# Rank biases set early, modulation in the gate's product, x of layer 0 in halves, weights announced in two steps

### What does this kernel compute?

```
# layer 0
c   = layernorm(cond) * gamma + beta
h   = gelu(c @ W1 + bias1)
w   = h @ W2 + bias2                       # split in a1, b1, a2, b2, each 256 x 8 per batch entry
mid = gelu(x @ base_down + (x @ a2) @ b2.T)
out = mid @ base_up.T + (mid @ b1) @ a1.T
x   = x + (x + out)
# layer 1
gate_logits = concat(mean over all, head + proprio, wrist + proprio) @ gate_w + gate_b
scale, shift = split(silu(cond) @ time_w + time_b)
gate_scores = softmax(gate_logits * (1 + scale) + shift)   # top 2 of 4 experts
y = sum over the 2 experts of weight * mask * (gelu(x @ ew1 + eb1) @ ew2 + eb2)
x = x + y + gelu(x @ sw1 + sb1) @ sw2 + sb2
```

### What does the change do?

- `rank_bias`: in stage 0 the bias of the whole b side (256 columns) is put into PSUM with a start, behind the a side's bias; in stage 1 one pair of 512 columns sets the bias of the a and b side at once, in the place of `spin(2)` between `rank_side_b(0, 0)` and `fold(0, 0, 0)`. The rows then accumulate on top, and `s_lra`, `s_lrb` are raised by their last row. One `spin(2)` becomes `spin(1)`.
- The modulation's products are added over k on DVE and go into `to_sum`, beside the gate's sums; the gate's product with ones has 24 columns instead of 8, and `route_logits` adds the bias and 1 (two DVE operations more there). `MOD_PS`'s own product, `s_modprod`, `s_modps` and `s_mod` are gone.
- `x_half` and the low part of layer 0 work in halves k, each with its own count (`s_x0hi`, `s_x0lo`). `s_xhi` and `s_xlo` count only layer 1's.
- `effective` raises `s_effhi` after the high part and `s_eff` after the low part. `mid_high` waits for them apart: for lt = 0 it goes over k, for lt = 1 first over the high parts, then over the low ones. `mid_low` goes over k outside and lt inside.
- The orders: PE runs `mid_low(0)` before `mid_high(1)` and `mid_low(1)` before `fold(0, 1, 1)`; DVE takes block 1's low part before `effective(0, 0, 1)`, and `mid_split(2)` behind `effective(1, 0, 1)`; SP issues x 3 before its wait for `s_hc` and so before base 1.

```diff
@@ SP
             load_w2(1, 2)
+            load_x(3)
             sp.wait_ge(s_hc, 1)
             load_base(1)
-            load_x(3)
@@ ACT
             def x_half(blk):
                 act.wait_ge(s_x[blk], 16)
-                a.activation(x_hi[:, blk, :, :], x[:, blk, :, :], ACT.Identity).then_inc(s_xhi, 1)
+                for k in range(KT):
+                    a.activation(x_hi[:, blk, k, :], x[:, blk, k, :],
+                                 ACT.Identity).then_inc(s_x0hi, 1)
@@ DVE
-                ALU.mult).then_inc(s_modprod, 1)
-            dve.wait_ge(s_modps, 1)
...
+                ALU.mult))
+            step(v.tensor_tensor(mod_sum, mod_prod[:, :, 0, :], mod_prod[:, :, 1, :], ALU.add))
...
-                step(v.tensor_copy(eff_hi[stage][:, b, :, n], eff[:, b, :, :]))
+                v.tensor_copy(eff_hi[stage][:, b, :, n], eff[:, b, :, :]).then_inc(s_effhi, 1)
+                dve.wait_ge(s_effhi, at)
...
+            def x0_rest(blk):
+                for k in range(KT):
+                    dve.wait_ge(s_x0hi, blk * KT + k + 1)
+                    v.tensor_tensor(x_lo[:, blk, k, :], x[:, blk, k, :],
+                                    x_hi[:, blk, k, :].bitcast(fp32),
+                                    ALU.subtract).then_inc(s_x0lo, 1)
...
             effective(0, 0, 0)
             effective(0, 1, 0)
-            x_rest(0, 0)
+            x0_rest(0)
+            x0_rest(1)
             effective(0, 0, 1)
-            x_rest(1, 0)
             effective(0, 1, 1)
             mid_split(0)
-            x_rest(2, 0)
+            x0_rest(2)
             mid_split(1)
-            x_rest(3, 0)
-            mid_split(2)
+            x0_rest(3)
             effective(1, 0, 0)
             effective(1, 0, 1)
+            mid_split(2)
             effective(1, 1, 0)
             effective(1, 1, 1)
...
             def route_logits():
                 dve.wait_ge(s_gate, 1)
+                step(v.tensor_tensor(mod[:, :, :], MOD_PS.rearrange("p (b n) -> p b n", b=B),
+                                     par[:, C_GBIAS + E:C_GBIAS + 3 * E].unsqueeze(1)
+                                     .to_broadcast([P, B, 2 * E]), ALU.add))
+                step(v.tensor_scalar(mod[:, :, 0:E], mod[:, :, 0:E], 1.0, None, ALU.add))
@@ PE
+                if c == 1 and stage == 0:
+                    pe.wait_ge(s_auxlo, 1)
+                    rank_bias(LRA_PS[0], P, D, False)
+                    last = rank_bias(LRB_PS[0], P + D, D, True)
                 if c == 1:
...
+                    last.then_inc(s_lra, 1)
...
-                rank_bias(dst, P + (2 * stage + 1) * D + lh * P, P).then_inc(s_lrb, 1)
+                last.then_inc(s_lrb, 1)
...
             rank_side_a(0, 0)
-            spin(2)
+            spin(1)
             rank_side_a(0, 1)
-            pe.wait_ge(s_modprod, 1)
-            for k in range(KT):
-                last = mm(MOD_PS, ones[:, :], mod_prod[:, :, k, :], start=k == 0, stop=k == KT - 1)
-            last.then_inc(s_modps, 1)
             spin(2)
             rank_side_b(0, 0)
-            spin(2)
+            rank_bias(down_ps[:, 1, :], P + 2 * D, 2 * D, True)
             fold(0, 0, 0)
...
+                    pe.wait_ge(s_effhi, eff_at(0, lt, b))
+                    if lt == 0:
+                        pe.wait_ge(s_eff, eff_at(0, lt, b))
+                        for k in range(KT):
+                            pe.wait_ge(s_x0hi, blk * KT + k + 1)
+                            mm(dst, eff_hi[0][:, b, k, n], x_hi[:, blk, k, :], start=k == 0,
+                               stop=False)
+                            mm(dst, eff_lo[0][:, b, k, n], x_hi[:, blk, k, :], start=False,
+                               stop=False)
+                    else:
...
             mid_high(0)
+            mid_low(0)
             mid_high(1)
-            mid_low(0)
+            mid_low(1)
             fold(0, 1, 1)
-            mid_low(1)
             rank_side_a(1, 0)
...
-                    mm(GATE_PS, ones[:, :], gate_sum[:, :, :], start=True,
+                    mm(down_ps[:, 2, 0:B * 3 * E], ones[:, :], to_sum[:, :], start=True,
                        stop=True).then_inc(s_gate, 1)
```

More of the change, by code:

```diff
@@ L173, in build @@
         GATE_PS = down_ps[:, 2, 0:B * E]
+        MOD_PS = down_ps[:, 2, B * E:B * 3 * E]
+        gate_sum = to_sum[:, 0:B * E].rearrange("p (b e) -> p b e", b=B)
+        mod_sum = to_sum[:, B * E:].rearrange("p (b e) -> p b e", b=B)
         s_small = sem("small_loaded")
@@ L202, in build @@
         s_effrd = sem("effective_product_copied")
+        s_effhi = sem("effective_rounded")
         s_eff = sem("effective_ready")
+        s_x0hi = sem("layer0_x_hi_ready")
+        s_x0lo = sem("layer0_x_lo_ready")
         s_xhi = sem("x_hi_ready")
@@ L514, in effective, with x1_rest @@
                                 ALU.subtract).then_inc(s_eff, 1)
-            def x_rest(blk, layer):
-                dve.wait_ge(s_xhi, layer * BLOCKS + blk + 1)
+            def x0_rest(blk):
[4 more added lines that the diff above has]
+                                    ALU.subtract).then_inc(s_x0lo, 1)
+            def x1_rest(blk):
+                dve.wait_ge(s_xhi, blk + 1)
                 v.tensor_tensor(x_lo[:, blk, :, :], x[:, blk, :, :],
@@ L558, in _ @@
             layer0_result(1)
-            x_rest(0, 1)
+            x1_rest(0)
             layer0_result(2)
@@ L738, in rank_bias, with rank_rows @@
                           skip_group_check=True)
-            def rank_rows(dst, rows_sb, r, k, part):
+            def rank_rows(dst, rows_sb, r, k, part, start=False):
                 quad = 32 * (r % 4)
@@ L744, in rank_rows @@
                 return mm(dst[quad:quad + 32, :], h_diag[:, at:at + 32], rows_sb[:, part, :],
-                          start=r < 4 and k == 0, stop=False, skip_group_check=True)
+                          start=start, stop=True, skip_group_check=True)
             def rank_side_a(stage, c):
@@ L751, in rank_side_a @@
                     for k in range(KT):
-                        rank_rows(LRA_PS[stage], rows_sb, r, k, (r - 4 * c) * KT + k)
+                        last = rank_rows(LRA_PS[stage], rows_sb, r, k, (r - 4 * c) * KT + k,
+                                         start=stage == 0 and r < 4 and k == 0)
+                if c == 1 and stage == 0:
+                    pe.wait_ge(s_auxlo, 1)
+                    rank_bias(LRA_PS[0], P, D, False)
+                    last = rank_bias(LRB_PS[0], P + D, D, True)
                 if c == 1:
-                    if stage == 0:
-                        pe.wait_ge(s_auxlo, 1)
-                    rank_bias(LRA_PS[stage], P + 2 * stage * D, D).then_inc(s_lra, 1)
+                    last.then_inc(s_lra, 1)
             def rank_side_b(stage, lh):
@@ L816, in mid_high @@
                     n = slice(lt * P, (lt + 1) * P)
-                    pe.wait_ge(s_eff, eff_at(0, lt, b))
                     if tile >= 4:
                         pe.wait_ge(s_gelu, tile - 3)
-                    for k in range(KT):
-                        mm(dst, eff_lo[0][:, b, k, n], x_hi[:, blk, k, :], start=k == 0, stop=False)
-                        mm(dst, eff_hi[0][:, b, k, n], x_hi[:, blk, k, :], start=False, stop=False)
+                    pe.wait_ge(s_effhi, eff_at(0, lt, b))
[8 more added lines that the diff above has]
+                    else:
+                        for k in range(KT):
+                            mm(dst, eff_hi[0][:, b, k, n], x_hi[:, blk, k, :], start=k == 0,
+                               stop=False)
+                        pe.wait_ge(s_eff, eff_at(0, lt, b))
+                        for k in range(KT):
+                            mm(dst, eff_lo[0][:, b, k, n], x_hi[:, blk, k, :], start=False,
+                               stop=False)
             def mid_low(blk):
                 b = blk // HALVES
[L826 to L829, removed]
+                for k in range(KT):
+                    pe.wait_ge(s_x0lo, blk * KT + k + 1)
+                    for lt in range(KT):
+                        n = slice(lt * P, (lt + 1) * P)
                         last = mm(up_ps[:, (blk * KT + lt) % 4, :], eff_hi[0][:, b, k, n],
                                   x_lo[:, blk, k, :], start=False, stop=k == KT - 1)
-                    last.then_inc(s_up, 1)
+                        if k == KT - 1:
+                            last.then_inc(s_up, 1)
             def mid_down(blk):
@@ L876, in expert_up @@
                 if g < BLOCKS * PAIRS and q == 0:
-                    pe.wait_ge(s_xlo, BLOCKS + blk + 1)
+                    pe.wait_ge(s_xlo, blk + 1)
                 pe.wait_ge(s_wlo, unit * PAIRS + q + 1)
```

35 lines of the change are left out of this document (12 added, 23 removed).

### What does the profiler show before the change?

How to read it: one execution, slowest core, us unless ns; L and a number is a source line. 1 busy time by engine, 2 the same in 40 slices (tenths; PEclk the granted TensorE clock), 3 DMA queues, 4 the chain that set the end, 5 groups by cost and what they waited for, 6 DMA issues and landing times.

```text
span 314.5 us, 3938 instructions
## 1 busy us (share of the span) xinstructions
PE 309.5 (98%) x1546; PEld 254.5 (81%) x1546; DVE 139.7 (44%) x218; ACT 171.5 (55%) x284; POOL 1.4 (0%) x22
## 2 busy tenths in 40 slices
PE   8999999999999999999999999999999999999995
PEld 8776888888888888888888888888888888888884
DVE  2375798847455415337142554143381323322332
ACT  3537698863656544575635665454755354453630
POOL 1000000000000000000000000000000000000000
PEclk9999999999999999999999999999999999999999
DMA  7999500004322400042200224010010000000101
GB/s 282 414 413 418 224 3 0 2 0 147 120 69 67 133 2 0 3 130 70 67 0 0 70 67 134 2 67 0 0 69 0 0 2 0 1 0 2 67 0 67
DMA packets 6514, 24.46 MB, mean 78 GB/s; under 512 B 728, under 2 KB 984, under 8 KB 5472
## 3 DMA queue, kind: packets, MB, share of 16 engines
q1 hardware_dynamic: 6336, 23.92, 20.8%
q10 hardware_dynamic: 160, 0.30, 0.3%
HBM read 22.12 MB, written 2.10 MB: 77 GB/s over the span
## 4 chain that ended last, share of the span: by engine, by line
PE 97%; ACT 1%; DVE 0%; issue 0%; DVEq 0%; POOL 0%; POOLq 0%
PE down_ps L724 15%; PE down_ps L726 15%; PE down_ps L725 15%; PE up_ps L724 14%; PE up_ps L726 14%; PE up_ps L725 14%; PE up_ps L731 3%; PE down_ps L744 2%; PE up_ps L821 1%; PE up_ps L822 1%; PE up_ps L830 1%; PE down_ps L777 1%; ACT x_hi L351 1%; PE down_ps L735 1%; ACT mid_hi L361 0%; PE up_ps L787 0%
## 5 line engine op out<-in xcount | busy, mean ns | idle before, releaser
L690 DVE TENSOR_TENSOR h_lo<-act_out,h_hi 128x1024 fp32r<-128x1024 f32 x48 | 58.8, 1225 | 146.5 <-ACT act_out L373 146.5
L372 ACT ACTIVATE h_hi<-up_ps,bias_sel 128x512 fp32r<-128x512 f32 x64 | 44.2, 690 | 81.6 <-PE up_ps L726 81.3
L724 PE MATMUL up_ps<-x_hi,wa_lo 128*128 128x512 f32 x128 | 49.9, 390 | 0.0
L726 PE MATMUL up_ps<-x_lo,wa_hi 128*128 128x512 f32 x128 | 49.8, 389 | 0.0
L725 PE MATMUL up_ps<-x_hi,wa_hi 128*128 128x512 f32 x128 | 49.8, 389 | 0.0
L726 PE MATMUL down_ps<-h_lo,wa_hi 128*128 128x512 f32 x128 | 49.8, 389 | 0.0
L724 PE MATMUL down_ps<-h_hi,wa_lo 128*128 128x512 f32 x128 | 49.8, 389 | 0.0
L725 PE MATMUL down_ps<-h_hi,wa_hi 128*128 128x512 f32 x128 | 49.8, 389 | 0.0
L373 ACT ACTIVATE act_out<-up_ps,bias_sel 128x512 f32<-128x512 f32 x64 | 43.7, 682 | 0.0
L372 ACT ACTIVATE h_hi<-up_ps,par 128x512 fp32r<-128x512 f32 x32 | 22.0, 689 | 30.4 <-PE up_ps L726 30.2
L725 PEld LDWEIGHTS down_ps<-h_hi,wa_hi 128*128 128x128 f32 x128 | 24.0, 188 | 5.0
(11 more groups left out here) (131 smaller groups left out, 343.3 us busy)
## 6 DMA issues: line engine op xcount, KB each, us to landing
landing<-experts SPq DMA_DIRECT2D x20, 512.0 KB, 4.1
w<-w SPq DMA_DIRECT2D x8, 1024.0 KB, 14.5
x<-xT SPq DMA_DIRECT2D x4, 512.0 KB, 16.3
yT<-x SPq DMA_DIRECT2D x7, 256.0 KB, 2.0
par<-small SPq DMA_DIRECT2D x1, 313.0 KB, 4.1
w1s<-w ACTq DMA_DIRECT2D x1, 256.0 KB, 4.3
base_w<-base SPq DMA_DIRECT2D x1, 256.0 KB, 8.3
w1s<-base SPq DMA_DIRECT2D x1, 256.0 KB, 20.2
```

Source lines behind the costliest of these rows:

```text
L372: a.activation(h_hi[:, g % RING, j, :], src, ACT.Gelu_apprx_tanh, **bias(j))
L690: v.tensor_tensor(h_lo[:, g % RING, :, :], act_out[:, g % 2, :, :], h_hi[:, g % RING, :, :].bitcast(fp32), ALU.subtract).then_inc(s_split, 1)
L724: mm(dst, w_lo, v_hi, start=start, stop=False)
L726: return mm(dst, w_hi, v_lo, start=False, stop=stop)
```

### How fast was the old version?

| what | us |
|---|---|
| median of 3 runs (316.23 to 316.31) | 316.27 |
| the profiled execution | 316.27 |
| its span | 314.5 |
| PE busy | 309.5 (98%) |
| ACT busy | 171.5 (55%) |
| DVE busy | 139.7 (44%) |

### What was expected?

TensorE's own list bounds the kernel (97% of the chain of waits); it would run 2.4 us ahead before mid_down(0), less pauses for ACT and DVE, so 1.85 off the 314.5 span, 312.65, plus 1.8 around it: 314.4 us, range 313.6 to 315.3.

### What happened to the run time?

New time over old: 0.9955, so close to no change.

The changed kernel takes 314.77 us (median of 5 runs, 314.67 to 315.35) against 316.31 of the kernel before in the same session; the ratio is 0.9955, with a 95% interval from 0.9944 to 0.9965. That is 1.5 us, and the span of the profiled execution falls by as much, from 314.5 to 313.0. The forecast was 314.4, a gain of 1.85.

A forecast was written before the change was run, and what follows sets the result against it.

The forecast's parts named there:

- the two later pauses: PE stands 0.3 us before stage 1's folds, for ACT's copy, and 0.25 before mid_down(0)'s second tile, for DVE.
- Stage 0: To 18.4 us: b rows at 13.06, folds near 14.6 and 16.45, mid_high(0) at 17.6 instead of 18.41.
- What is late next: Around 29 us: x of block 3 lands at 29.0, not 29.62; through ACT's fixed order, fold(1,0,0) comes at 32.4.
- The rank biases: Stage 1's three bias pairs, moved into one hidden 512-wide pair, give 0.43, 0.36 and 0.36 us on PE.
- the earlier folds of stage 0: Without the bias pairs, fold(0,0,0) moves from 15.02 to about 14.6, the later folds from 17.02 to 16.45.
- The pause for lr_b: Before fold(1,0,0), PE waits 0.3 us for ACT's copy: 32.1 by PE's own list, 32.4 by ACT's.
- the pause for effective(1,1,0): Second tile of mid_down(0), due at 37.7, waits 0.25 us for DVE, which does mid_split(2) first; stands at 38.0.
- The mod edits: Modulation sums moved to DVE and the gate's product: cost taken as 0; 0.35 without the cover in route_logits.
- Rival B: x of block 3 doesn't land earlier, ACT's chain starts 0.6 later: gain 1.25, time 315.0; 13%.
- rival C: The stretch from 38 to 52 us takes the gain back through DVE's line: gain 0.3 to 0.9, 315.7; 7%.
- Rival A: ACT's and DVE's two pauses don't show; the gain is PE's own, 2.4 us, time 313.9; 17%.
- Rival D: Fewer spins let TensorE's clock fall to 1.2 GHz; from 13 to 25 us, time 320.4; 4%.

The follow-up runs named there:

- The experiment on x 3: Changed kernel with x of block 3 issued behind base 1 again: 315.45 us, ratio 0.9975.

### Why was the prediction right, and where it missed?

The sign, the size to a fifth, the place and the two later pauses came out as forecast, if not the sizes of the pauses; the time missed by 0.4 us, inside the range. What fills the 0.4 are terms between 13 and 26 us, and one of the prediction's reasons for a later one was off.

- **Stage 0.** Right to the b rows (13.18, forecast 13.06), the folds (14.88 and 16.57, forecast 14.6 and 16.45) and the chunk that bounds them. The first missed term is "the first product of `mid_high(0)` may start at 17.6". It started at 17.89. The half took 0.63 us and not 0.60, started 0.1 later than taken (x of block 0 landed at 3.83 + 13.3 = 17.13, not 16.96), and PE ran 0.15 behind its end, where 0.05 (17.31 + 1.05 to 18.41) separated them before. I had carried over the hand-over of the old `mid_high`; with the new one it is 0.14 even for a whole `x_hi` (17.19 + 1.06 to 18.39).
- **This lateness is not what arrived.** `mid_high(1)` hangs on DVE's low part of block 0. In the two profiled executions without later spins `mid_high(0)` started at 17.55 and 17.82, and `mid_high(1)` at 20.69 in both, `mid_high(2)` at 25.00 and 24.97. The second of them shows PE's own pace, 2.87 us for the twelve matmuls between; by it the changed kernel's `mid_high(1)` could have come at 20.76. It came at 20.91 (forecast 20.7): DVE's second half ended at 20.29 instead of 20.2, and from there to `mid_high(1)` it took 0.62 and not the 0.46 of two matmuls at full pace, as a matmul behind a wait is followed only 0.3 us later (17.89 to 18.19). The next 0.12 are `fold(0,1,1)`: it took 24.21 - 23.68 = 0.53 ahead of the rank rows, and 0.36 before (23.33 to 23.69), where `mid_low(1)` followed it. So `mid_high(2)` came at 25.23 (forecast 24.9).
- **What is late next.** The step named the load of x 3 alone, at 29.0; the load came at 29.12, but ACT was in `lr_a` of stage 1 (from 28.55) until 29.3, a step that hangs on PE's own list. The experiment on x 3 shows that the two are a hair apart: 0.7 us more on the load cost 0.55. The copy `lr_b` ended at 32.54 (forecast 32.3) and PE's own list at 32.53 (forecast 32.1); since only the later one counts, the folds came no more than 0.3 late, at 32.68 instead of 32.4. The seventh matmul stood at 38.34 instead of 38.0.
- **The rank biases** as the largest part: shown, 1.06 alone and 0.9 in the company of the rest. Of the forecast sum, the three pairs of stage 1 (1.15) count, the earlier folds of stage 0 don't by themselves: without halves and the new order x of block 1 takes them back.
- **The pause for lr_b**, 0.15 instead of 0.3 because PE's own list was later than forecast, and **the pause for effective(1,1,0)**, 0.24 as forecast at 0.25: both shown by experiments that removed them.
- **The mod edits** at 0: shown within the spread of the runs (0.06 between the medians).
- **Rival B** (x 3 not earlier) is refuted by the trace, rival C (something between 38 and 52 us takes it back) too: the seventh matmul and the end move alike. Rival A failed, as both pauses were there. **Rival D** did not happen with the spins that the change leaves, in any of five runs, but it is real for this kernel. The argument against it, that pauses of 0.2 us had left the clock alone, was too weak: twelve more dummy passes taken away bring it on. The Trainium skill (TensorE: Matmul & The Clock Gate, "Why this matters for your kernels") names long idle gaps between bursts of matmuls as what brings the clock down; here the kernel without later spins, whose longest wait between 8 and 18 us was 1.3 us in its two traces (neither of a slow execution), had a lower mean clock in 7 of 12 runs, so for this kernel the measurement counts.

### What carries over to other kernels?

Taking work off the busy engine's list helps only as far as the next engines in their fixed orders can follow; write down, for each of them, what stands ahead of the one result that is awaited, and put what nobody awaits soon (here `mid_split(2)`) into a stretch in which that engine idles anyway. A single line moved in the queue of loads can be worth a good part of such a rewrite (here 0.55 to 0.7 of 1.5 us), where all transfers are back to back. Dummy matmuls that seem to fill nothing may hold the clock: take them out only with enough runs to see a second kind of time, and look at the durations of like matmuls as well as at the granted clock.

### What was not expected of the hardware?

- TensorE's granted clock fell in some executions and not in others of one and the same kernel: 317.4 against 314.7 us, seven to five, with the spins between 8 and 13 us gone. The stretch at 0.50 in the one trace that has it, with nine spins at the start, came after waits of 1.75, 0.73 and 1.02 us, not during the longest.
- The granted clock of the windows does not show every stretch at the lower level: 32 passes of 128x256 took 3.67 us in one execution and 2.13 in another, with 1.00 in the windows of both.
- The first matmul of `mid_high(0)` starts 0.05 us after the end of `x_hi` with the old form of `mid_high` (before, and with the bias edit alone) and 0.14 to 0.15 with the new one (changed, without the bias edit, with whole x, without spins). The new form waits for the matrices first and for x last, directly ahead of the matmul. Whether that is the cause wasn't tried.
- A variant whose x of block 3 overtook chunk 2 moved the landings in just the order of issue: x 3 at 26.75, chunk 2 at 29.17, still in time for its rows at 29.36.
